# One half of a subtraction moved from VectorE to GpSimd, and one cast moved ahead on ScalarE, in a cross-attention stage

## The chip, the cores and the metric

The kernel runs on one core of a Trainium2 chip. The metric is the device time of one execution in microseconds (us). The engines are PE (TensorE), DVE (VectorE), ACT (ScalarE), POOL (GpSimd) and SP (SyncE, which only issues DMAs here). Each runs its own instructions in order and waits for others through semaphores.

## The reference, cut to what matters

The program is a small two-layer network with six residual blocks on `x` (8 sequences of 64 tokens, width 256). The change lies in the fourth block, a cross-attention with 16 heads of width 64 against a context of 1024 rows per sequence:

```python
def _L1_xattn_ref(query, key, value, w_q, w_k, w_v, w_o):
    scale = HEAD_DIM ** (-0.5)
    q = (query @ w_q).reshape(B, Q, HEADS, HEAD_DIM).transpose(0, 2, 1, 3)
    k = (key @ w_k).reshape(B, Kl, HEADS, HEAD_DIM).transpose(0, 2, 1, 3)
    v = (value @ w_v).reshape(B, Kl, HEADS, HEAD_DIM).transpose(0, 2, 1, 3)
    attn = jax.nn.softmax(jnp.einsum('bhqd,bhkd->bhqk', q, k) * scale, axis=-1)
    out = jnp.einsum('bhqk,bhkd->bhqd', attn, v)
    return out.transpose(0, 2, 1, 3).reshape(B, Q, HEADS * HEAD_DIM) @ w_o
x = x + _L1_xattn_ref(_layernorm(x), ctx_1024, ctx_1024, ...)
```

## The kernel before, in words

The stage is the second half of `xattn1`. The queries have been multiplied with `w_k` beforehand (`qc`), so scores are taken against the raw context and the attended rows are rows of the raw context; `w_v` and `w_o` are applied at the end. To keep fp32 accuracy each matmul operand is split into a high part (a cast to fp32r) and a low part (the value minus the high part), and `product3` (L182) issues three matmuls for each product.

Work goes by groups `G = 4b + g`: sequence (batch) b from 0 to 7, g from 0 to 3, 32 in all. A group holds two tiles n = 2G and 2G+1 of 128 rows (two heads of 64 queries) by 1024 keys. For each tile:
- PE: `pe_scores` (L1612), 12 matmuls of 512 columns into two PSUM banks. It waits until the exponential of the tile two before has been read.
- DVE: `dve_maximum` (L1600), the row maximum. ACT: `act_exponentials` (L1595). DVE: `dve_divide` (L1605), a reciprocal and a multiplication in place. DVE: `turn` (L1915), a transpose in blocks of 32 by 32.
- SP: `put` (L1772) writes the tile to DRAM, and `fetch` (L1779) reads it back as four DMAs in another layout into `pT_lo`. SP's order in a group is put(2G), put(2G+1), fetch(2G), fetch(2G+1). A fetch waits for its put to land and for the outputs of the group two before.
- ACT: `high` (L1858) casts the fetched tile into `pT_hi`. DVE: `low` (L1922) subtracts it in place, 128 x 1024.
- PE: `outputs` (L1970), 48 matmuls of 256 columns for the two tiles of a group, against `cN` (the keys). ACT copies the result out (`outputs`, L1862).

The steps are spread over groups by an order written out by hand on each engine. In the loop's pass for group G, PE does scores of G and outputs of G-2; ACT copies the outputs of G-3, does both exponentials of G and then `high` of both tiles of G-1; DVE does `low` of both tiles of G-2, then maxima, divides and transposes of G.

Once per batch, other work comes in. `keys` splits the context rows into `cN_hi` (ACT, L1851) and `cN_lo` (POOL, four pieces, L1824). `features` (ACT, L1844) and `pool_features` (POOL, L1592) do the same for the transposed context of the next batch. `queries` splits `qc` (ACT L1579, DVE L1584). SP issues `load_keys` (1 MB, after the fetches of g = 2) and `load_features` (1 MB, after those of g = 3). In the last batch the weight `w_o` takes the place of the keys and has its own semaphore.

After the last group PE does `values(0)`, `values(1)` (L1984, product with `w_v`), `outputs(30)`, `values(2)`, `values(3)`, then the first `project` products with `w_o`, `outputs(31)` and the rest.

Of the kernel before, what the change touches and what calls it, by code (L numbers as in the profile page):

```python
# [4 lines left out]
F32 = mybir.dt.float32  # L5
# [7 lines left out]
P = 128  # L13
# [47 lines left out]
class Core:  # L61
# [21 lines left out]
    def sem(self, name):  # L83
        s = self.nc.alloc_semaphore(name=name)
        self.sems.append(s)
        return s
# [1447 lines left out]
def xattn1(core, a, finished, early):  # L1534
# [7 lines left out]
    with ExitStack() as ctx:  # L1542
# [199 lines left out]
        with ExitStack() as inner:  # L1742
# [10 lines left out]
            n_hi, n_lo = sem("n_hi"), sem("n_lo")  # L1753
            turned_ready, rows_in = sem("turned_ready"), [sem(f"rows{i}_in") for i in range(2)]
            pT_in = [sem(f"pT{i}_in") for i in range(2)]
            hi_ready, lo_dve = sem("hi_ready"), sem("lo_dve")
            o_psum, o_read = sem("o_psum"), sem("o_read")
            o2 = [q[:].rearrange("p c n -> p (c n)").rearrange("p (r n) -> p r n", n=NT) for q in qb]
            wo2 = [t[:].rearrange("p c s -> p (c s)").rearrange("p (h d) -> p h d", d=D) for t in cT[0]]
            v_psum, oT_act, oT_dve = sem("v_psum"), sem("oT_act"), sem("oT_dve")  # L1760
            wo_in, wo_hi, wo_lo = sem("wo_in"), sem("wo_hi"), sem("wo_lo")
            y_psum, x_out, x_stats = sem("y_psum"), sem("x_out"), sem("x_stats")
            LAST = NG * B - 1
            groups = [(b, g) for b in range(B) for g in range(NG)]
# [5 lines left out]
            @block.sync  # L1770
            def _(sp):
                def put(n):  # L1772
                    sp.wait_ge(turned_ready, n + 1)
                    if n >= SLOTS:
                        sp.wait_ge(pT_in[n % 2], 64 * (n // 2 - 1))
                    sp.dma_start(rows[n % SLOTS, :, :], turned[:, n % 2, :, :].rearrange("p j w -> p (j w)")
                                 ).then_inc(rows_in[n % 2], 16)

                def fetch(n):  # L1779
                    G = n // 2  # L1780
                    sp.wait_ge(rows_in[n % 2], 16 * (n // 2 + 1))
                    if n >= 2:
                        sp.wait_ge(pT_in[n % 2], 64 * (n // 2))
                    if G >= 2:
                        sp.wait_ge(o_psum, 2 * G - 2)
                    for j in range(4):
                        sp.dma_start(pT_lo[G % 2][QD * j:QD * j + QD, n % 2, :, :].bitcast(F32),
                                     rows[n % SLOTS, :, S // 4 * j:S // 4 * (j + 1)].rearrange("(i k) w -> k i w", k=QD)
                                     ).then_inc(pT_in[n % 2], 16)

                sp.wait_ge(t_lo, 4)
                load_features(sp, 1)
                for b, g in groups:
                    G = NG * b + g
                    put(2 * G)
                    put(2 * G + 1)
                    fetch(2 * G)
                    fetch(2 * G + 1)
                    if g == 2:
                        sp.wait_ge(n_hi, 2 * b + 2)  # L1800
                        sp.wait_ge(n_lo, 4 * b + 4)
                        if b + 1 < B:
                            load_keys(sp, b + 1)
                        else:
                            sp.dma_start(wo, a["L1_xattn_w_o"].rearrange("(h p) o -> p h o", p=P)).then_inc(wo_in, 16)
                    if g == 3 and b + 1 < B:
                        sp.wait_ge(t_hi, 2 * b + 4)
                        sp.wait_ge(t_lo, 4 * b + 8)
                        if b + 2 < B:
                            load_features(sp, b + 2)  # L1810
                        else:
                            sp.dma_start(wv, a["L1_xattn_w_v"].rearrange("(c p) o -> p c o", p=P)).then_inc(v_in, 16)
                early.sync(sp)

            @block.gpsimd
            def _(pool):
                early.gpsimd()
                nc.clear_and_free_semaphores(prepared)

                def keys(b, c):  # L1820
                    for i in range(2):
                        ks, cols = slice(KM // 2 * i, KM // 2 * (i + 1)), slice(c * P, c * P + P)
                        pool.wait_ge(n_hi, 2 * b + c + 1)
                        nc.gpsimd.tensor_tensor(cN[1][:, ks, cols], raw[:, ks, cols], cN[0][:, ks, cols].bitcast(F32),  # L1824
                                                ALU.subtract).then_inc(n_lo, 1)

                keys(0, 0)
                keys(0, 1)
                for b in range(B):
                    if b >= 1:  # L1830
                        keys(b, 0)
                        keys(b, 1)
                    if b + 1 < B:
                        pool_features(pool, b + 1)
                pool.wait_ge(wo_hi, 1)
                nc.gpsimd.tensor_tensor(wo2[1], wo, wo2[0].bitcast(F32), ALU.subtract).then_inc(wo_lo, 1)

            @block.scalar
            def _(act):
# [39 lines left out]
                for b, g in groups[1:]:  # L1879
                    G = NG * b + g  # L1880
                    if G >= 3:
                        outputs(G - 3)
                    if g == 2:
                        if b >= 1:
                            keys(b, 1)
                        if b + 1 < B:
                            features(b + 1, 0)
                            features(b + 1, 1)
                    if g == 3 and b + 1 < B:
                        queries(b + 1, 0)  # L1890
                    if g == 0:
                        queries(b, 1)
                    exponentials(2 * G)
                    exponentials(2 * G + 1)
                    high(2 * G - 2)
                    if g == 1 and b >= 1:
                        keys(b, 0)
                    high(2 * G - 1)
                outputs(LAST - 2)
                act.wait_ge(wo_in, 16)  # L1900
                nc.scalar.copy(wo2[0], wo).then_inc(wo_hi, 1)
                attended(0)
                attended(1)
                high(2 * LAST)
# [9 lines left out]
            def _(dve):  # L1914
# [21 lines left out]
                for b, g in groups[1:]:  # L1936
                    G = NG * b + g
                    if G >= 2:
                        low(2 * G - 4)
                        low(2 * G - 3)  # L1940
                    if g == 3 and b + 1 < B:
                        dve_queries(dve, b + 1, 0)
                    if g == 0:
                        dve_queries(dve, b, 1)
                    for r in range(2):
                        dve_maximum(dve, b, 2 * g + r)
                    for r in range(2):
                        dve_divide(dve, b, 2 * g + r)
                        turn(2 * G + r)
                low(2 * LAST - 2)  # L1950
                low(2 * LAST - 1)
                rest(0)
                rest(1)
# [15 lines left out]
            def _(pe):  # L1969
                def outputs(G, c):  # L1970
                    b, g = G // NG, G % NG
                    pe.wait_ge(lo_dve, 2 * G + 2)
                    if G >= 2:
                        pe.wait_ge(o_read, G - 1)
                    for m in range(KM):
# [25 lines left out]
                for b, g in groups[1:]:  # L2001
# [3 lines left out]
                    if G >= 2:  # L2005
                        for c in range(DC):
                            outputs(G - 2, c)
                pe.wait_ge(v_in, 16)
                pe.wait_ge(exp_ready, HP * B)
                values(0)  # L2010
                values(1)
# [852 lines left out]
```

## Time and profile before

| | us |
|---|---|
| median of 3 runs | 969.79 (969.46 to 970.39) |
| the profiled execution's own time | 969.79 |
| its span, first to last instruction | 967.9 |
| PE busy | 915.0 (95%) |
| DVE busy | 632.5 (65%) |
| ACT busy | 499.4 (52%) |
| POOL busy | 194.2 (20%) |
| mean granted TensorE clock | 0.981 |

The profile is of one execution. The shares are averages over all stages; the touched stage runs from about 425 to about 808 us. Busy time of PE has modelled ends and overlaps between matmuls, so an idle PE is a sure sign of a wait, and a busy one says little of how well it is used.

### The profile page before, as it was taken

Reading aid. Unit: us, or ns where it says so; the run is one execution under the profiler, and the core shown is the slowest. Engines: PE = TensorE matmul, PEld = TensorE weight load, DVE = VectorE, ACT = ScalarE, POOL = GpSimd, SP = SyncE. Lnnn points to the kernel's source line nnn. Section 1 sums busy time; section 2 is a strip of 40 time slices with the busy share of each in tenths; the row PEclk is TensorE's granted clock in tenths of the full one; section 3 lists DMA queues with packets and bytes.
Section 4 is the critical chain, followed back from the end, with each engine's and each line's share of the span. In section 5 each row is a group of like instructions: output and inputs, shape, how many; then the busy total and the mean of one; then the engine's idle time right before and its main releaser. Section 6 shows DMA issues by size and latency. Waiting matters only on the chain. (4 is left out here: it accounts for less than half of the span.)

```text
span 967.9 us, 20204 instructions
## 1 busy us (share of the span) xinstructions
PE 915.0 (95%) x8260; PEld 748.3 (77%) x8260; DVE 632.5 (65%) x864; ACT 499.4 (52%) x716; POOL 194.2 (20%) x188
## 2 busy tenths in 40 slices
PE   8999999888989998979999999999999999998996
PEld 7888888756669996558999889998898877566554
DVE  5677776768634345569897989897979752376221
ACT  5777776543466663546464655655464441412331
POOL 2000000020224440322040413223140210421101
PEclk9999999899989999999999999999999999997998
DMA  5221110020213323238987888977878780899994
GB/s 156 73 69 49 49 49 5 3 66 9 60 45 96 88 77 124 50 107 229 259 204 235 224 239 209 252 212 225 225 232 232 226 246 4 266 340 258 332 327 126
DMA packets 103847, 151.91 MB, mean 157 GB/s; under 512 B 11009, under 2 KB 84434, under 8 KB 103762
## 3 DMA queue, kind: packets, MB, share of 16 engines
q1 hardware_dynamic: 102930, 148.35, 52.9%
q0 software_dynamic: 832, 2.36, 0.8%
q8 instruction: 62, 1.02, 0.4%
q14 instruction: 23, 0.19, 0.1%
HBM read 114.50 MB, written 36.18 MB: 156 GB/s over the span
## 5 line engine op out<-in xcount | busy, mean ns | idle before, releaser
L186 PE MATMUL ps<-f_pT_hi,f_cN_hi 128*128 128x256 f32 x512 | 146.1, 285 | 4.5 <-DVE f_pT_lo L1924 4.5
L186 PE MATMUL ps<-f_pT_lo,f_cN_hi 128*128 128x256 f32 x512 | 146.8, 287 | 0.0
L186 PE MATMUL ps<-f_pT_hi,f_cN_lo 128*128 128x256 f32 x512 | 145.3, 284 | 0.0
L445 DVE SCALAR_TENSOR_TENSOR a_u<-ps,a_floor,a_cap 128x1024 f32<-128x1024 f32 x64 | 79.2, 1280 | 48.5 <-PE ps L540 48.0
L186 PEld LDWEIGHTS ps<-f_pT_hi,f_cN_hi 128*128 128x128 f32 x512 | 96.4, 188 | 10.1 <-DVE f_pT_lo L1924 8.5
L1924 DVE TENSOR_TENSOR f_pT_lo<-f_pT_lo,f_pT_hi 128x1024 fp32r<-128x1024 f32 x64 | 82.7, 1314 | 30.9 <-ACT f_pT_hi L1860 30.8
L1860 ACT CAST f_pT_hi<-f_pT_lo 128x1024 fp32r<-128x1024 f32 x64 | 67.1, 1049 | 67.9 <-DMA f_pT_lo<-f_turned_rows 67.5
L186 PEld LDWEIGHTS ps<-f_pT_hi,f_cN_lo 128*128 128x128 f32 x512 | 97.9, 191 | 0.0
L186 PEld LDWEIGHTS ps<-f_pT_lo,f_cN_hi 128*128 128x128 f32 x512 | 96.5, 188 | 0.8
L1824 POOL TENSOR_TENSOR f_cN_lo<-e_raw,f_cN_hi 128x512 fp32r<-128x512 f32 x32 | 47.9, 1521 | 243.5 <-ACT f_cN_hi L1851 243.5
L356 ACT ACTIVATE a_pr<-a_u,a_nb 128x1024 f32<-128x1024 f32 x64 | 73.8, 1153 | 44.0 <-DVE a_u L445 42.8
L1597 ACT ACTIVATE xn<-ps,e_negmax 128x1024 f32<-128x1024 f32 x32 | 35.7, 1116 | 92.0 <-DVE e_negmax L1602 92.0
L1602 DVE TENSOR_REDUCE e_negmax<-ps 128x1 f32<-128x1024 f32 x64 | 76.0, 1215 | 6.7 <-PE ps L186 6.6
L186 PE MATMUL ps<-e_cT_hi,e_qb_hi 128*128 128x512 f32 (+1 forms) x160 | 61.4, 384 | 5.1 <-ACT xn L1597 2.6
L186 PE MATMUL ps<-e_cT_hi,e_qb_lo 128*128 128x512 f32 (+1 forms) x160 | 59.9, 374 | 0.0
L186 PE MATMUL ps<-e_cT_lo,e_qb_hi 128*128 128x512 f32 (+1 forms) x160 | 59.7, 373 | 0.0
L1041 POOL TENSOR_TENSOR d_w_lo<-d_w,d_w_hi 128x512 fp32r<-128x512 f32 x32 | 41.3, 1289 | 77.0 <-ACT d_w_hi L1068 77.0
L186 PE MATMUL ps<-f_cT_hi,e_qb_lo 128*128 128x512 f32 x128 | 50.5, 394 | 0.0
L186 PE MATMUL ps<-f_cT_lo,e_qb_hi 128*128 128x512 f32 x128 | 50.2, 392 | 0.0
L186 PE MATMUL ps<-f_cT_hi,e_qb_hi 128*128 128x512 f32 x128 | 49.8, 389 | 0.0
L1107 DVE TENSOR_TENSOR d_h_lo<-d_h,d_h_hi 128x512 fp32r<-128x512 f32 x32 | 23.9, 747 | 36.5 <-ACT d_h_hi L1088 36.5
L96 PE MATMUL ps<-ident 128*128 128x128 f32 x242 | 35.5, 311 | 8.4 <-PEq L2053 2.6
(412 smaller groups left out, 2193.9 us busy)
## 6 DMA issues: line engine op xcount, KB each, us to landing
f_turned_rows<-f_turned SPq DMA_DIRECT2D x64, 512.0 KB, 4.7
f_pT_lo<-f_turned_rows SPq DMA_DIRECT2D x256, 128.0 KB, 3.3
k_w<-in_L_ffn_W SPq DMA_DIRECT2D x30, 1024.0 KB, 14.5
a_ctxT<-in_ctxT SPq DMA_DIRECT2D x16, 512.0 KB, 4.7
d_w<-in_L_ffn_w SPq DMA_DIRECT2D x32, 256.0 KB, 2.7
e_raw<-in_ctxT SPq DMA_DIRECT2D x8, 1024.0 KB, 7.7
e_raw<-in_ctx SPq DMA_DIRECT2D x32, 256.0 KB, 6.3
k_b<-in_L_ffn_b SPq DMA_DIRECT2D x14, 256.0 KB, 11.6
```

The lines of the kernel that those rows point to most:

```text
L96: self.nc.tensor.matmul(self.bank(bank)[:, 0:P], self.ident[:], self.ident[:], start=True, stop=True)
L186: last = nc.tensor.matmul(out, a[i], b[j], start=start and n == 0, stop=stop and n == 2, skip_group_check=skip)
L356: A.activation(pr[:, n % NP, :], u[:, n % NU, :], ACT.Square, bias=nb[:], scale=HD ** -0.5).then_inc(p_ready, 1)
L445: V.scalar_tensor_tensor(u[:, n % NU, :].rearrange("p (r w) -> p r w", r=RT), core.psum[:, 0:2048].rearrange("p (r w) -> p r w", r=RT)[:, ...
L1041: self.c.nc.gpsimd.tensor_tensor(lo[:], raw[:], hi[:].bitcast(F32), ALU.subtract).then_inc(self.lo[i], 1)
L1107: V.tensor_tensor(self.hp[1][:, f % self.RG, :], self.h[:, f % self.RH, :], self.hp[0][:, f % self.RG, :].bitcast(F32), ALU.subtract).then ...
L1597: nc.scalar.activation(pr[p % NPR], core.ps[p % 2][:], ACT.Exp, bias=negmax[:, p:p + 1], accum_out=total[:, p:p + 1]).then_inc(exp_ready, 1)
L1602: nc.vector.tensor_reduce(negmax[:, p:p + 1], core.ps[p % 2][:], AX, ALU.max, negate=True).then_inc(max_ready, 1)
L1824: nc.gpsimd.tensor_tensor(cN[1][:, ks, cols], raw[:, ks, cols], cN[0][:, ks, cols].bitcast(F32), ALU.subtract).then_inc(n_lo, 1)
L1860: nc.scalar.copy(moved(pT_hi, n), moved(pT_lo, n).bitcast(F32)).then_inc(hi_ready, 1)
L1924: nc.vector.tensor_tensor(moved(pT_lo, n), moved(pT_lo, n).bitcast(F32), moved(pT_hi, n).bitcast(F32), ALU.subtract).then_inc(lo_dve, 1)
```

## The change

Of the two `low` subtractions of a group, that of the even tile goes to POOL, with its own semaphore `lo_pool`, in the pass for the group after (one pass earlier in the order than on DVE), but for the last even tile, which stays on DVE. POOL's two `keys` pieces and the features are placed around it. On ACT, `high(2G-2)` now stands between the two exponentials of a group. PE's outputs wait for both semaphores. The load of `w_o` shares the semaphore `v_in` with that of `w_v`, and both ACT's cast of `w_o`, which now stands ahead of the copy of the outputs of group 29, and `values(0)` on PE wait until both weights are there.

```diff
@@ -1753,12 +1753,12 @@
             n_hi, n_lo = sem("n_hi"), sem("n_lo")
             turned_ready, rows_in = sem("turned_ready"), [sem(f"rows{i}_in") for i in range(2)]
             pT_in = [sem(f"pT{i}_in") for i in range(2)]
-            hi_ready, lo_dve = sem("hi_ready"), sem("lo_dve")
+            hi_ready, lo_pool, lo_dve = sem("hi_ready"), sem("lo_pool"), sem("lo_dve")
             o_psum, o_read = sem("o_psum"), sem("o_read")
             o2 = [q[:].rearrange("p c n -> p (c n)").rearrange("p (r n) -> p r n", n=NT) for q in qb]
             wo2 = [t[:].rearrange("p c s -> p (c s)").rearrange("p (h d) -> p h d", d=D) for t in cT[0]]
             v_psum, oT_act, oT_dve = sem("v_psum"), sem("oT_act"), sem("oT_dve")
-            wo_in, wo_hi, wo_lo = sem("wo_in"), sem("wo_hi"), sem("wo_lo")
+            wo_hi, wo_lo = sem("wo_hi"), sem("wo_lo")
             y_psum, x_out, x_stats = sem("y_psum"), sem("x_out"), sem("x_stats")
             LAST = NG * B - 1
             groups = [(b, g) for b in range(B) for g in range(NG)]
@@ -1802,7 +1802,7 @@
                         if b + 1 < B:
                             load_keys(sp, b + 1)
                         else:
-                            sp.dma_start(wo, a["L1_xattn_w_o"].rearrange("(h p) o -> p h o", p=P)).then_inc(wo_in, 16)
+                            sp.dma_start(wo, a["L1_xattn_w_o"].rearrange("(h p) o -> p h o", p=P)).then_inc(v_in, 16)
                     if g == 3 and b + 1 < B:
                         sp.wait_ge(t_hi, 2 * b + 4)
                         sp.wait_ge(t_lo, 4 * b + 8)
@@ -1824,13 +1824,22 @@
                         nc.gpsimd.tensor_tensor(cN[1][:, ks, cols], raw[:, ks, cols], cN[0][:, ks, cols].bitcast(F32),
                                                 ALU.subtract).then_inc(n_lo, 1)
 
+                def low(n):
+                    pool.wait_ge(hi_ready, n + 1)
+                    nc.gpsimd.tensor_tensor(moved(pT_lo, n), moved(pT_lo, n).bitcast(F32), moved(pT_hi, n).bitcast(F32),
+                                            ALU.subtract).then_inc(lo_pool, 1)
+
                 keys(0, 0)
                 keys(0, 1)
-                for b in range(B):
-                    if b >= 1:
+                for b, g in groups:
+                    G = NG * b + g
+                    if g == 2 and b >= 1:
+                        keys(b, 1)
+                    if G >= 1:
+                        low(2 * G - 2)
+                    if g == 1 and b >= 1:
                         keys(b, 0)
-                        keys(b, 1)
-                    if b + 1 < B:
+                    if g == 2 and b + 1 < B:
                         pool_features(pool, b + 1)
                 pool.wait_ge(wo_hi, 1)
                 nc.gpsimd.tensor_tensor(wo2[1], wo, wo2[0].bitcast(F32), ALU.subtract).then_inc(wo_lo, 1)
@@ -1891,14 +1900,14 @@
                     if g == 0:
                         queries(b, 1)
                     exponentials(2 * G)
+                    high(2 * G - 2)
                     exponentials(2 * G + 1)
-                    high(2 * G - 2)
                     if g == 1 and b >= 1:
                         keys(b, 0)
                     high(2 * G - 1)
+                act.wait_ge(v_in, 32)
+                nc.scalar.copy(wo2[0], wo).then_inc(wo_hi, 1)
                 outputs(LAST - 2)
-                act.wait_ge(wo_in, 16)
-                nc.scalar.copy(wo2[0], wo).then_inc(wo_hi, 1)
                 attended(0)
                 attended(1)
                 high(2 * LAST)
@@ -1936,7 +1945,6 @@
                 for b, g in groups[1:]:
                     G = NG * b + g
                     if G >= 2:
-                        low(2 * G - 4)
                         low(2 * G - 3)
                     if g == 3 and b + 1 < B:
                         dve_queries(dve, b + 1, 0)
@@ -1947,7 +1955,6 @@
                     for r in range(2):
                         dve_divide(dve, b, 2 * g + r)
                         turn(2 * G + r)
-                low(2 * LAST - 2)
                 low(2 * LAST - 1)
                 rest(0)
                 rest(1)
@@ -1969,7 +1976,8 @@
             def _(pe):
                 def outputs(G, c):
                     b, g = G // NG, G % NG
-                    pe.wait_ge(lo_dve, 2 * G + 2)
+                    pe.wait_ge(lo_pool, min(G + 1, LAST))
+                    pe.wait_ge(lo_dve, G + 1 + G // LAST)
                     if G >= 2:
                         pe.wait_ge(o_read, G - 1)
                     for m in range(KM):
@@ -2005,7 +2013,7 @@
                     if G >= 2:
                         for c in range(DC):
                             outputs(G - 2, c)
-                pe.wait_ge(v_in, 16)
+                pe.wait_ge(v_in, 32)
                 pe.wait_ge(exp_ready, HP * B)
                 values(0)
                 values(1)
```

## Rows read from the trace of the kernel before

**Rows 1.** Windows, most of the stage: PE, PEld, DVE, ACT, POOL busy; PEclk, DMA, GB/s.
```profile
541.00:776.00 235.00, 232.59 (x1464) 209.73 (x1463) 203.34 (x216) 124.79 (x169) 56.36 (x38) 1.00 0.83 229
```

**Rows 2.** Waits of the stage, 430 to 810 us: total us, times, longest.
```profile
ACT f_pT_hi L1860 <- DMA f_pT_lo<-f_turned_rows: 67.5, 43, 5.5
DVE f_pT_lo L1924 <- ACT f_pT_hi L1860: 30.8, 23, 3.8
...
PEld ps L186 <- DVE f_pT_lo L1924: 8.5, 10, 1.8
...
PE ps L186 <- DVE f_pT_lo L1924: 4.5, 8, 1.4
```

**Rows 3.** Windows between fetches of groups 10 to 14, columns as before.
```profile
542.80:557.10 14.30, 14.04 (x85) 12.28 (x84) 13.82 (x15) 5.75 (x8) 0.61 (x1) 1.00 1.01 257
557.10:569.80 12.70, 12.70 (x85) 11.71 (x84) 11.07 (x14) 6.13 (x9) 0.00 (x0) 1.00 0.86 248
569.80:578.00 8.20, 8.20 (x55) 7.54 (x54) 5.39 (x9) 4.34 (x6) 1.48 (x2) 1.00 0.79 243
578.00:589.20 11.20, 10.77 (x71) 9.56 (x69) 10.72 (x10) 9.10 (x12) 10.30 (x7) 1.00 0.54 154
```

**Rows 4.** Timeline of SP, 519 to 592 us: start, duration, instruction.
```profile
524.24 2.87 SPq L1787 DMA_DIRECT2D f_pT_lo<-f_turned_rows  x5
...
542.83 4.28 SPq L1787 DMA_DIRECT2D f_pT_lo<-f_turned_rows  x8
547.21 1.85 SPq L1570 DMA_DIRECT2D e_raw<-in_ctx  x4
...
569.83 3.98 SPq L1787 DMA_DIRECT2D f_pT_lo<-f_turned_rows  x8
```

**Rows 5.** Timeline of DVE, 430 to 446 us.
```profile
433.94 0.75 DVE L1610 TENSOR_SCALAR xn<-xn,e_total 128x1024 f32<-128x1024 f32 x1
434.80 1.25 DVE L1919 STREAM_TRANSPOSE f_turned<-xn 128x1024 f32<-128x1024 f32 x1
...
438.18 1.22 DVE L1924 TENSOR_TENSOR f_pT_lo<-f_pT_lo,f_pT_hi 128x1024 fp32r<-128x1024 f32 x1
```

**Rows 6.** Groups by line, POOL: a subtraction of the same shape.
```profile
L1653 POOL TENSOR_TENSOR e_wk_lo<-e_wk,e_wk_hi 128x1024 fp32r<-128x1024 f32 x2 | 4.7, 2356 | 20.8 <-ACT e_wk_hi L1678 20.8
```

**Rows 7.** Timeline of DVE, 482 to 489.5 us.
```profile
484.35 2.37 DVE L1924 TENSOR_TENSOR f_pT_lo<-f_pT_lo,f_pT_hi 128x1024 fp32r<-128x1024 f32 x1 [1.14 <-ACT f_pT_hi L1860]
```

**Rows 8.** Timeline of POOL, 482 to 489.5 us.
```profile
482.98 2.66 POOL L1824 TENSOR_TENSOR f_cN_lo<-e_raw,f_cN_hi 128x512 fp32r<-128x512 f32 x2 [35.86 <-ACT f_cN_hi L1851]
```

**Rows 9.** Timeline of ACT, 519 to 540 us.
```profile
529.22 1.05 ACT L1860 CAST f_pT_hi<-f_pT_lo 128x1024 fp32r<-128x1024 f32 x1 [5.45 <-DMA f_pT_lo<-f_turned_rows]
```

**Rows 10.** Timeline of ACT, 430 to 441 us.
```profile
432.50 1.11 ACT L1597 ACTIVATE xn<-ps,e_negmax 128x1024 f32<-128x1024 f32 x1 [4.31 <-DVE e_negmax L1602]
...
437.10 1.05 ACT L1860 CAST f_pT_hi<-f_pT_lo 128x1024 fp32r<-128x1024 f32 x1 [2.26 <-DMA f_pT_lo<-f_turned_rows]
```

**Rows 11.** Line 1787, 588.9 to 591.5 us: one fetch that follows a put.
```profile
L1787 SPq DMA_DIRECT2D f_pT_lo<-f_turned_rows x4: 303/418/781, 589.2 to 591.3; - x4
...
DMA to landing us min/median/max: 3.4/3.5/3.8
```

**Rows 12.** Timeline of SP, 430 to 456 us.
```profile
440.44 3.64 SPq L1787 DMA_DIRECT2D f_pT_lo<-f_turned_rows  x8
...
449.98 4.29 SPq L1787 DMA_DIRECT2D f_pT_lo<-f_turned_rows  x8
```

**Rows 13.** Timeline of SP, 770 to 792 us.
```profile
772.29 4.43 SPq L1787 DMA_DIRECT2D f_pT_lo<-f_turned_rows  x8
776.82 0.40 SPq L1805 DMA_DIRECT2D e_raw<-in_L_xattn_w_o  x1
```

**Rows 14.** Timeline of PE, 780.9 to 790 us: the first values.
```profile
781.43 3.71 PE L1991 MATMUL ps<-e_qc,e_raw 128*64 128x512 f32 x16
```

**Rows 15.** Timeline of ACT, 776 to 808 us.
```profile
784.75 1.91 ACT L1901 CAST e_cT_hi<-e_raw 128x2048 fp32r<-128x2048 f32 x1 [2.11 <-DMA e_raw<-in_L_xattn_w_o]
```

## The prediction, made before the changed kernel was run

> **What bounds the kernel now.** I read the page first (its shares are in the table above), then the windows and the waits of the stage that the diff touches, then the timelines of its engines. In the touched stage (L1742 to L2041, 425 to 808 us) PE is the busy one: 232.59 of 235 us between 541 and 776, while DVE has 203 and POOL 56 [rows 1]. It waits very little: 8.5 us of weight loads and 4.5 us of matmuls for `f_pT_lo` [rows 2]. If every one of these waits went, the gain would be 5 to 8 us. Behind PE stand two slower things that the reader should see. ACT waits 67.5 us, 43 times, for the fetched `pT_lo` [rows 2]: the fetches arrive late. And the four groups of one batch take 14.3, 12.7, 8.2 and 11.2 us from fetch to fetch, 46.4 together, with the DMA share at 1.01 and 0.86 in the first two and 0.79 and 0.54 in the others [rows 3]. The first two carry a 1 MB load each (keys, features) between the fetches, as the `e_raw` issue shows [rows 4]. So DMA falls behind PE while it loads, and catches up in the two groups without a load. Over the whole stage a batch takes 46.0 us: the fetch of group 2 is issued at 449.98 [rows 12], that of group 30 at 772.29 [rows 13], 322.3 us for seven batches. PE without its idle time would need at most 46.0 × 232.59 / 235 = 45.5 of them. So the pipeline is within 1 us a batch of PE's own pace and has a small reserve of DMA time in its two short groups.
>
> **The change, part by part.**
>
> *The half of `low` that moves to POOL.* 31 of DVE's 64 subtractions leave DVE. One takes DVE 1.22 us [rows 5], so it is relieved of about 1.2 us a group. The nearest POOL row, a subtraction of the same shape, takes 2.36 us [rows 6]. POOL has room: it starts when the cast `high(2G-2)` ends and finishes before `low(2G-1)` on DVE. By duration alone this is worth nothing on the path and takes away part of the PE waits, at most those 5 to 8 us.
>
> *What POOL's subtraction does to DVE.* When a DVE subtraction met two POOL ones in a row, it took 2.37 us instead of 1.22: it began at 484.35 [rows 7], the second POOL one ended at 482.98 + 2.66 = 485.64 [rows 8], and DVE ended 1.1 us later. DVE waits out the running POOL instruction. In the new order the POOL subtraction starts about 1.1 us after `high` starts and ends at 3.45. The divide of the second tile wants to start at 1.0 + 1.44 = 2.45 (below) and so waits until 3.45. It is 0.75 us [rows 5]; I let it end 0.6 us after POOL, as its start overlaps by some 0.1 us (the 1.1 of 1.22 above). Price: about 0.85 us. The bounds are 0 and 2.36, and I take the value near the row.
> The Trainium skill, GPSIMD Engine Reference, "Key points", says that POOL shares its SBUF interfaces with VectorE, with contention for two-port modes and for two SBUF inputs, and "Engine selection" there says that two-input elementwise work is about twice as slow on POOL. The trace agrees, with 2.36 against 1.22 us. Without the contention the loop below would be 10.45 us instead of 11.3.
>
> *`high(2G-2)` ahead of `exponentials(2G+1)` on ACT.* This is the edit that decides. ACT runs in order, and `high(2G-2)` waits for a DMA. Before, ACT ran both exponentials and then waited: one such cast began at 529.22 after 5.45 us in which ACT sat idle, waiting for its fetch [rows 9]. Now that wait, and the cast, stand ahead of the second exponential. Behind it are queued, on DVE, the reciprocal, divide and transpose of tile 2G+1 and then `low(2G-1)` and the next maxima; on SP, `put(2G+1)`, and behind that, in order, `fetch(2G)`. `high(2G)` of the next group waits for that fetch. This closes a loop that takes one group per turn. Before, the loop ran over two.
> The length of the loop from a fetch that has landed:
> - cast 1.0 us until the next ACT instruction starts (1.05 long [rows 10]).
> - the exponential starts at 432.50 [rows 10] and its divide at 433.94 [rows 5]: 1.44; sum 2.45. With the POOL wait the divide ends at 4.05.
> - the transpose starts 0.1 later and takes 1.25 [rows 5]: 5.4, and the put is issued.
> - the fetch is issued 0.4 to 0.5 us after the put (a put is 0.34 long), and its four parts are started in about 2.0 us and land 3.5 us after their issue [rows 11]: 5.5. Sum 11.3 us.
>
> Now the four steps of a batch. In the two load groups DMA itself is the limit, and a later second put doesn't change the landing of the first, for which the fetch waits: 14.3 and 12.7 stay. In the third (from 569.83 [rows 4], 8.2 us [rows 3]) the fetch that opens it is issued with no fresh put in front and lands in about 5.0 us (issued at 524.24 [rows 4], its cast at 529.22 [rows 9]), and then 5.4 + 0.4 follow: 10.8. In the fourth the loop gives 11.3 against 11.2. The batch becomes 49.1 against 46.4, thus +2.7. The average batch of 46.0 is 0.4 shorter, in its short groups or its long ones; I take 3.0 a batch. There are seven such pairs of short groups: 21 us. PE can't hide this, since its own 45.5 is shorter; DMA's catching up was the only reserve.
>
> *The start of the stage.* The first cast waits until 437.10 [rows 10]; now `put(3)` comes at 442.5 and the second fetch at 442.9 instead of 440.44 [rows 12], landing at 448.4; the third fetch is then issued at 454.2 instead of 449.98 [rows 12]: +4.2 us.
>
> *The end of the stage.* `values(0)` now waits for both weights. It began at 781.43 [rows 14]; `w_o`, issued at 776.82 [rows 13], had landed only at 784.75, when ACT's cast of it began [rows 15]. That is 3.3 us of wait, on PE, ahead of `outputs(30)`, which followed at once. That ACT casts `w_o` before `outputs(29)` costs 1.9 us of ACT beside PE's 3.7 us of `values`, and its POOL half (4.6 us) is wanted only after two more blocks of PE: nothing. As load, wait and the following passes keep their distance from the last fetches, which are late too, I count +3.
>
> *`keys` spread over two places, features behind `low` on POOL, a high wait on another semaphore.* The key subtractions (1.3 us each) can lengthen `low(2G-1)` in one group of four by up to 1.3 us; PE waits for the fetch loop there anyway: nothing, with 0 and 7 × 1.3 = 9 us as bounds.
>
> Sum: 4.2 + 21 + 3 = 28.2 us. The profiled execution took 969.79 us itself (span 967.9), the same as the median of three: 998 us. The stage's PE waits of 5 us are inside the 46.0, so they are not taken off again.
>
> **The rivals.**
> - *Loop without the contention* (DVE slips its divide in first, or the casts come earlier): loop 10.45, third step 9.95, fourth 10.45; the batch grows from 46.4 to 47.4 in the batch shown, on average by 1.3, 9 in seven, with 3.3 at the start and 3 at the end: 985 us. For it: the divide and the POOL subtraction start within 1.3 us of each other, and which comes first hangs on small latencies; against it: [rows 7, 8].
> - *The load groups hide it.* The DMA queue may shorten its load steps (14.3, 12.7) because it gets fewer overlapping puts. If they shrink by 1.5 us each, the batch stays at 46.0 and only start and end remain: 977 us. Against it: a share of 1.01 leaves nothing to shrink in the first.
> - *Faster: DVE was the bound.* DVE is busy 13.82 of 14.3 us in the first window [rows 3] and PE's waits all name DVE's `f_pT_lo` [rows 2]. With half of them on POOL, `low` is done early and the 5 to 6 us of waits go: 964 us. It decides if the fetch has landed by the end of the first exponential, since then the cast delays nothing but 1 us. For it: in two groups of four (those of the third and fourth window) ACT hardly waits; against it: 43 of 64 casts waited, up to 5.5 us.
> - *No change:* both effects cancel, 968 to 972.
>
> **How the numbers follow.** The forecast (994 to 1004 by the bounds of contention and keys) gets 0.58, the loop without contention 0.16, the hidden one 0.09, faster 0.11, no change 0.06. From the cases: slower by over 0.2% 0.83, within 0.2% 0.06, faster 0.11; 0.2% is about what a measurement of this kernel can tell from no change. The range runs from 976 to 1007 us and leaves out the faster and the unchanged cases.
>
> **What the profile after would show.** Right: in ACT's timeline the second exponential starts 1.0 us behind the first cast; SP's second put comes 5 to 6 us after that cast's start and the fetch right behind it; from fetch to fetch the third group takes near 10.8 us instead of 8.2 and a batch 49; PE waits in every batch for `f_pT_lo` or `xnT`; divides of over 1.5 us; PE idle 3 us ahead of `values(0)`. Wrong: ACT's wait for fetches below 30 us in total, a batch of 46 us or less, or load groups that get shorter. If PE idles less than 5 us in the stage, the time is near 965.

## The result, and the profile after

The changed kernel takes 1002.3 us (median, 995.3 to 1004.4), against 970.1 us for the kernel before on the same chip (four executions; the 969.8 of the table above is of three of them): a ratio of 1.030, with a 95% interval of 1.023 to 1.037. It is slower by about 30 us. The profiled execution took 992.0 us itself, with a span of 990.0, so the profile has 22.1 us of it to show (990.0 against 967.9). The changed kernel spreads more from execution to execution (992 to 1004) than one profile can tell of.

The first view is that of the windows between the fetches of groups 10 to 14 in the changed kernel, the same groups as in [rows 3] (window, then its length, then busy time of PE, PEld, DVE, ACT and POOL with counts, then PEclk, DMA share, GB/s).

```profile
546.20:560.20 14.00, 14.00 (x88) 12.66 (x87) 13.52 (x13) 5.74 (x8) 7.44 (x4) 1.00 1.01 262
560.20:571.60 11.40, 10.94 (x69) 9.63 (x68) 8.79 (x10) 4.89 (x7) 2.42 (x1) 1.00 0.88 253
571.60:583.40 11.80, 11.35 (x72) 10.02 (x71) 7.79 (x9) 7.15 (x10) 4.82 (x3) 1.00 0.53 160
583.40:594.60 11.20, 9.47 (x58) 9.12 (x59) 9.62 (x10) 7.36 (x10) 8.76 (x6) 0.85 0.69 189
```

The third step, in which the kernel before caught up in 8.2 us, now takes 11.8, and DMA is busy for 0.53 of it instead of 0.79: it has time and nothing to do. This third step is the longest of the seven in the stage (10.4 to 11.8). The batch takes 48.4 us instead of 46.4. Over the seven batches from group 2 to group 30 the four steps average 13.9, 12.1, 10.7 and 11.3 us (before: 14.2, 13.0, 8.2 and 10.6), worked out from the times at which SP issues the fetches.

One turn of the loop, in the timelines of ACT, DVE, POOL and SP of the changed kernel (start, duration, instruction, idle time before it). On ACT the first exponential, the cast that waits for its fetch, and now behind it the second exponential:

```profile
572.57 1.12 ACT L1597 ACTIVATE xn<-ps,e_negmax 128x1024 f32<-128x1024 f32 x1 [3.87 <-DVE e_negmax L1602]
...
577.45 1.05 ACT L1869 CAST f_pT_hi<-f_pT_lo 128x1024 fp32r<-128x1024 f32 x1 [3.67 <-DMA f_pT_lo<-f_turned_rows]
578.41 1.12 ACT L1597 ACTIVATE xnT<-ps,e_negmax 128x1024 f32<-128x1024 f32 x1
```

On POOL and on DVE:

```profile
578.58 2.43 POOL L1829 TENSOR_TENSOR f_pT_lo<-f_pT_lo,f_pT_hi 128x1024 fp32r<-128x1024 f32 x1 [10.24 <-ACT f_pT_hi L1869]
```

```profile
579.64 0.16 DVE L1608 RECIPROCAL e_total<-e_total 128x1 f32<-128x1 f32 x1 [3.53 <-ACT xnT L1597]
579.84 1.72 DVE L1610 TENSOR_SCALAR xnT<-xnT,e_total 128x1024 f32<-128x1024 f32 x1
581.66 1.25 DVE L1928 STREAM_TRANSPOSE f_turned<-xnT 128x1024 f32<-128x1024 f32 x1
```

On SP the two puts (merged into one row, the second ends at 576.29 + 6.98 = 583.27) and the fetch right behind them:

```profile
576.29 6.98 SPq L1776 DMA_DIRECT2D f_turned_rows<-f_turned  x2
583.38 4.28 SPq L1787 DMA_DIRECT2D f_pT_lo<-f_turned_rows  x8
```

The reader sees the loop whole. DVE sat idle for 3.5 us until the exponential came. The divide of 0.75 us takes 1.72, as it ends 0.55 us after POOL's subtraction (578.58 + 2.43 = 581.01). The second put comes 5.5 us after the start of the cast and the fetch 5.9. SP's own waits over the stage show how the fetch hangs on the second put (who waited for whom: total, times, longest), first before, then after:

```profile
SPq L1787 <- DMA f_turned_rows<-f_turned: 94.5, 30, 7.9
SPq L1776 <- DVE f_turned L1919: 93.8, 47, 5.1
```

```profile
SPq L1776 <- DVE f_turned L1928: 165.2, 55, 6.2
SPq L1787 <- DMA f_turned_rows<-f_turned: 29.8, 30, 2.7
```

The puts (L1776) now wait 165.2 us for DVE's transposed tile instead of 93.8, and the fetches (L1787) wait only 29.8 us for a put to land instead of 94.5: when SP comes to a fetch, it has mostly just been held by the second put.

The waits of the other engines in the stage say the same:

```profile
ACT f_pT_hi L1869 <- DMA f_pT_lo<-f_turned_rows: 64.4, 42, 4.4
DVE e_total L1608 <- ACT xnT L1597: 51.2, 24, 4.3
PEld ps L186 <- issue: 29.7, 21, 3.0
...
PE ps L186 <- issue: 10.0, 12, 1.4
PE ps L186 <- DVE f_pT_lo L1933: 8.0, 4, 2.4
```

ACT waits for fetches as long as before (67.5 us in [rows 2]), but these waits now stand ahead of an exponential, and DVE waits 51.2 us for it. PE's rows of `issue` and `f_pT_lo` stand where the 4.5 us of [rows 2] stood; before the first matmul of the outputs of a group it waits for two semaphores, and one of them is put down to nothing that the profile shows. In all PE stands idle for 20.4 us of the 377 between 441 and 818 us; before, it was 5.2 of the 367 between 441 and 808.

At the end of the stage PE waits for `w_o`; the row is from PE's timeline, the windows below it are those of the two stretches behind the wait:

```profile
801.04 1.98 PE L1999 MATMUL ps<-e_qc,e_raw 128*64 128x512 f32 x4 [3.53 <-DMA e_raw<-in_L_xattn_w_o]
```

```profile
800.00:807.00 7.00, 5.96 (x14) 1.88 (x16) 0.93 (x2) 2.97 (x3) 4.01 (x1) 0.52 0.73 213
807.00:814.00 7.00, 7.00 (x54) 6.08 (x52) 1.92 (x2) 1.75 (x3) 0.50 (x1) 0.99 0.98 289
```

The wait is 3.5 us, and right behind it the granted clock is 0.52, close to the lower of its two levels (1.2 of 2.4 GHz): the two `values` took 6.6 us to the next block instead of 3.6 (781.43 to 785.07 before).

So the 22.1 us of the profiled executions add up. The stages ahead of this one were 2.9 us shorter in this execution. From the first maximum of group 1 to the fetch of group 2: 4.3 us more. From there to the fetch of group 30: 336.9 us against 322.3, 14.6 more. From that fetch to the start of the last outputs (818.85 against 796.25): 30.6 against 24.0, 6.6 more. The rest 0.5 less.

### The profile page after: what moved, and what is told of

The parts are those of the page before. It is cut to its first block and busy times, and to the rows that moved or that the text cites. A ratio compares the mean times of both kernels' runs of the same rounds, so it can differ in the third digit from the quotient of the medians.

```text
span 990.0 us, 20220 instructions
## 1 busy us (share of the span) xinstructions
PE 917.6 (93%) x8260; PEld 746.3 (75%) x8260; DVE 632.6 (64%) x833; ACT 498.3 (50%) x716; POOL 282.3 (29%) x219
## 3 DMA queue, kind: packets, MB, share of 16 engines
q0 software_dynamic: 832, 2.36, 0.8%
## 5 line engine op out<-in xcount | busy, mean ns | idle before, releaser
L1829 POOL TENSOR_TENSOR f_pT_lo<-f_pT_lo,f_pT_hi 128x1024 fp32r<-128x1024 f32 x31 | 74.7, 2408 | 197.5 <-ACT f_pT_hi L1869 197.5
L1933 DVE TENSOR_TENSOR f_pT_lo<-f_pT_lo,f_pT_hi 128x1024 fp32r<-128x1024 f32 x33 | 53.6, 1623 | 5.0 <-ACT f_pT_hi L1869 5.0
L1610 DVE TENSOR_SCALAR xnT<-xnT,e_total 128x1024 f32<-128x1024 f32 x32 | 53.3, 1666 | 1.1
L1824 POOL TENSOR_TENSOR f_cN_lo<-e_raw,f_cN_hi 128x512 fp32r<-128x512 f32 x32 | 50.7, 1616 | 0.8 <-ACT f_cN_hi L1860 0.8
```

Of the source, the lines that this page charges most:

```text
L1610: nc.vector.tensor_scalar(pr[p % NPR], pr[p % NPR], total[:, p:p + 1], None, ALU.mult).then_inc(p_ready, 1)
L1829: nc.gpsimd.tensor_tensor(moved(pT_lo, n), moved(pT_lo, n).bitcast(F32), moved(pT_hi, n).bitcast(F32), ALU.subtract).then_inc(lo_pool, 1)
L1933: nc.vector.tensor_tensor(moved(pT_lo, n), moved(pT_lo, n).bitcast(F32), moved(pT_hi, n).bitcast(F32), ALU.subtract).then_inc(lo_dve, 1)
```

## The experiments

Theory A is that of the forecast: the cast and its wait ahead of the second exponential close a loop of one group a turn through SP's queue, and it takes away the short steps in which DMA caught up. Theory B: POOL's subtraction is what costs, since DVE's divides wait for it. Theory C: DVE's relief is a gain that something hides. Each ratio below is to the kernel before, run beside it, with a 95% interval.

**The parts alone.** POOL's half with ACT's order and the end of before:

```diff
                     exponentials(2 * G)
-                    high(2 * G - 2)
                     exponentials(2 * G + 1)
+                    high(2 * G - 2)
...
-                act.wait_ge(v_in, 32)
-                nc.scalar.copy(wo2[0], wo).then_inc(wo_hi, 1)
                 outputs(LAST - 2)
+                act.wait_ge(wo_in, 16)
+                nc.scalar.copy(wo2[0], wo).then_inc(wo_hi, 1)
...
-                pe.wait_ge(v_in, 32)
+                pe.wait_ge(v_in, 16)
```

> The changed kernel with ACT's order of before (both exponentials, then high(2G-2)) and the end of the stage of before; what is left of the change is the half of low on POOL. Theory A (the cast and its wait for the fetch ahead of the second exponential close a loop of one group a turn): the loop is open again, the short steps of the batch return to 8 to 9 and 10 to 11 us, and the time is 965 to 974 us, with PE waits of the kernel before partly gone. Theory B (POOL's subtraction is what costs, since DVE's divides wait for it): the time stays above 985 us. Theory C (DVE was the bound, its relief is a gain that the order hides): below 966 us.

Measured: 974.0 us, ratio 1.006 (1.003 to 1.009). The steps of a batch are back at 14.2, 12.4, 8.1 and 11.4 us. The loop is gone, and with it most of the cost, which is what A had set (965 to 974 us). B, which asked for more than 985 us, isn't the main cost. C falls too: moving half of the subtractions off DVE is a loss, of 6 us.

The reverse, the kernel before with ACT's order alone:

```diff
                     exponentials(2 * G)
-                    exponentials(2 * G + 1)
                     high(2 * G - 2)
+                    exponentials(2 * G + 1)
```

> The kernel before with one edit: high(2G-2) between the two exponentials on ACT; all of low on DVE. Theory A: the loop closes without POOL's share of it (about 10.45 us a turn by the rows, 0.85 less than with it); third step of a batch near 10.0, fourth near 10.5, batch 47.4, time 980 to 988 us. Theory B: within 3 us of the kernel before, 970 us.

Measured: 989.8 us, ratio 1.019 (1.013 to 1.024). The steps average 14.0, 12.8, 9.9 and 11.6 us, a batch 48.3. The one line that puts the cast ahead of the second exponential carries about 18 of the 30 us. That is 2 us above the range that A had set. The row of PE's waits:

```profile
PE ps L186 <- DVE f_pT_lo L1924: 14.6, 8, 2.6
```

That is PE waiting for the same tile as in [rows 2], 14.6 us instead of 4.5. The third step came out as expected (9.9 for 10.0), the fourth 1 us longer (11.6 for 10.5). Here both subtractions are still DVE's and follow the late transpose; that this is the reason was not tested.

The end of the stage alone:

```diff
-                            sp.dma_start(wo, ...).then_inc(wo_in, 16)
+                            sp.dma_start(wo, ...).then_inc(v_in, 16)
...
+                act.wait_ge(v_in, 32)
+                nc.scalar.copy(wo2[0], wo).then_inc(wo_hi, 1)
                 outputs(LAST - 2)
-                act.wait_ge(wo_in, 16)
-                nc.scalar.copy(wo2[0], wo).then_inc(wo_hi, 1)
...
-                pe.wait_ge(v_in, 16)
+                pe.wait_ge(v_in, 32)
```

> The kernel before with the edits of the end alone: w_o on the semaphore of w_v, values(0) on PE waits for both, ACT casts w_o ahead of the outputs of group 29. If PE's wait for w_o costs as the prediction has it: plus 3.3 us, 973 us, with PE idle 3 us or so ahead of L1991. If something hides it: 970 us.

Measured: 969.8 us, ratio 1.0025 (0.9991 to 1.0060), which can't be told from nothing, nor from the 3.3 us expected. The profile shows the wait itself, but of 1.2 us only:

```profile
781.64 3.70 PE L1991 MATMUL ps<-e_qc,e_raw 128*64 128x512 f32 x16 [1.22 <-DMA e_raw<-in_L_xattn_w_o]
```

And the changed kernel with the old end:

> The changed kernel with the end of the stage of before. By the prediction 3 us less than the changed kernel, 997 to 1000 us. If the parts don't add (the late casts of the last groups come to be what PE waits for), less than 1.5 us.

Measured: 995.9 us, ratio 1.027 (1.023 to 1.032), beside 1.030 of the changed kernel: 3 us, by two intervals that overlap. The three parts alone add up to 2.8% of 3.0%. In this run's profile the batch was 50.1 us long, against 48.1 in the profile of the changed kernel, with the same loop in both; two profiles of nearly one order differ by 14 us over the stage.

**What POOL's subtraction costs.** POOL's half is cut to 16 of 1024 columns, in the changed kernel and then in the first experiment. In the other columns of the even tiles the subtraction is left out.

```diff
-                    nc.gpsimd.tensor_tensor(moved(pT_lo, n), moved(pT_lo, n).bitcast(F32), moved(pT_hi, n).bitcast(F32),
+                    nc.gpsimd.tensor_tensor(moved(pT_lo, n)[:, 0:16], moved(pT_lo, n)[:, 0:16].bitcast(F32), moved(pT_hi, n)[:, 0:16].bitcast(F32),
```

> The changed kernel with POOL's half of low cut to 16 of its 1024 columns (the low parts of the even tiles are left wrong): DVE keeps its relief and POOL no longer holds up its divides. By the prediction's loop 0.85 us less a turn: third step 10.0, fourth 10.4, 6 to 10 us less than the changed kernel, 985 to 995 us. If POOL's wait is the main cost (theory B): near 970 us. If it is none: the same as the changed kernel, 996 us or more.

Measured: 986.9 us, ratio 1.021 (1.016 to 1.025), about 9 us less than the changed kernel. The windows between the fetches of groups 12, 13 and 14:

```profile
578.20:588.60 10.40, 8.63 (x47) 7.22 (x46) 4.14 (x6) 4.99 (x7) 2.05 (x3) 0.92 0.56 156
588.60:598.80 10.20, 10.20 (x66) 9.32 (x65) 8.14 (x10) 8.11 (x11) 8.12 (x7) 0.92 0.75 207
```

The two steps of the loop average 9.7 and 10.5 us, where 10.0 and 10.4 were expected. DVE's second divide shows the difference (group by line: busy, mean ns), first in the changed kernel, then with 16 columns:

```profile
L1610 DVE TENSOR_SCALAR xnT<-xnT,e_total 128x1024 f32<-128x1024 f32 x32 | 53.3, 1666 | 1.1
```

```profile
L1610 DVE TENSOR_SCALAR xnT<-xnT,e_total 128x1024 f32<-128x1024 f32 x32 | 25.1, 783 | 1.1
```

> Run e1 (POOL's half with ACT's order and the end of before) with the same cut to 16 columns. It isolates what DVE's relief is worth with nothing against it: by the prediction's first part up to 5 us of PE's waits, 963 to 967 us. If it comes out as the kernel before, the relief is worth nothing, and the 6 us of e1 are POOL's hold on DVE alone.

Measured: 965.6 us, ratio 0.999 (0.996 to 1.002). DVE has 38 us less to do in the stage (31 subtractions of 1.22 us) and no gain shows. The interval leaves room for one of 0.45%, about 4 us, and no more. In the order of before, too, the whole subtraction on POOL holds up the second divide. Its line in the first experiment (shortest, median, longest in ns):

```profile
L1610 DVE TENSOR_SCALAR xnT<-xnT,e_total x32: 752/1953/2931, 430.1 to 781.5; 128x1024 f32<-128x1024 f32 x32
```

The median is 1953 ns, against 750 for the divide of [rows 5]. That goes with the 6 us of that experiment, which the cut to 16 columns takes away. Where on the path they arise was not found: its average batch, 46.05 us, is that of the kernel before.

**The link on SP's queue.** The changed kernel and the kernel before, each with one swap:

```diff
-                    put(2 * G + 1)
                     fetch(2 * G)
+                    put(2 * G + 1)
```

> The changed kernel with one swap on SP: fetch(2G) is issued ahead of put(2G+1). ACT's order and POOL's half stay. Theory A needs the link from put(2G+1) to fetch(2G) on SP's queue: without it high(2G) no longer waits for the second exponential of the group before, the third step of a batch falls below 10 us, and the time falls by 8 us or more, to 978 to 992 us. If the cost is anything in ACT's or DVE's order alone (theory B among them), the swap brings nothing: 994 us or more. What speaks against A's gain: the put now stands behind the fetch's wait for the outputs of the group two before.

> The kernel before with the same swap. There the loop spans two groups, so nothing is to be opened; if the late fetches are what PE's 5 us of waits come from, 963 to 967 us; if the put that is held back costs as much, 968 to 976 us. The difference to the run above shows the worth of the link in the changed kernel alone.

Measured: 1040.7 us for the changed kernel (ratio 1.075, 1.069 to 1.082) and 1045.1 us for the one before (1.080, 1.074 to 1.087). Both expectations missed by far. The swap holds the second put back behind a fetch that waits for the first put to land; this is the row of SP's waits in the kernel before with the swap:

```profile
SPq L1787 <- DMA f_turned_rows<-f_turned: 262.2, 64, 9.1
```

It makes a second and worse serial chain, put, landing, fetch, put, landing, fetch, so this pair doesn't settle the link. What speaks for it is SP's waits in the first section; no run opened this link alone. Where this chain sets the pace, the changed kernel is no slower than the one before (the intervals overlap): its 30 us are no fixed price of its edits, they come from what waits for what.

**DMA's reserve.** Both kernels with the loads of keys and features for all batches but the first cut to 16 columns; the scores of these batches are taken against old context.

```diff
-            sp.dma_start(rawT[:], a["ctxT"][b, :, :]...).then_inc(t_in, 16)
+            n = S if b == 0 else 16
+            sp.dma_start(rawT[:, :, 0:n], a["ctxT"][b, :, 0:n]...).then_inc(t_in, 16)
...
+                n = D if b == 0 else 16
+                sp.dma_start(raw[QD * j:QD * j + QD, :, 0:n], a["ctx"]...).then_inc(n_in, 16)
```

> The changed kernel, in which the loads of features and keys for all batches but the first bring 16 columns only (64 to 128 KB instead of 1 MB; the scores of these batches are taken against old context). Theory A with DMA's catching up as the lost reserve: without the loads nothing has to be caught up; every step is about 11.3 us, PE's own pace, and the time is 968 to 978 us, with at most 10 us more than the kernel before with the same small loads. If every turn of the loop or every POOL subtraction costs by itself, the two differ by 20 us or more.

> The kernel before with the same small loads (same part left out). A batch is PE's own 45.3 us instead of 46.1: 5 us less than the kernel before, 962 to 965 us.

Measured: 984.1 us (1.016, 1.011 to 1.021) and 962.0 us (0.995, 0.992 to 0.998). The kernel before gains 5 us as expected. The changed one gains some 14 and stays 22 us behind, not 10. Windows between fetches of groups 10 to 14, first of the changed kernel, then of the one before, both with small loads:

```profile
546.90:559.10 12.20, 12.20 (x78) 11.06 (x77) 11.72 (x11) 5.62 (x8) 7.52 (x4) 1.00 0.66 179
559.10:570.30 11.20, 11.20 (x73) 10.25 (x72) 9.78 (x11) 4.89 (x7) 2.40 (x1) 1.00 0.70 189
570.30:581.60 11.30, 11.30 (x74) 10.31 (x73) 8.61 (x10) 7.07 (x10) 4.74 (x3) 1.00 0.66 187
581.60:593.10 11.50, 11.11 (x72) 9.88 (x71) 9.75 (x10) 7.34 (x10) 8.90 (x6) 1.00 0.67 184
```

```profile
542.00:552.30 10.30, 10.30 (x70) 9.51 (x69) 9.82 (x12) 4.98 (x8) 0.00 (x0) 1.00 0.82 212
552.30:562.70 10.40, 10.40 (x70) 9.58 (x69) 9.90 (x12) 5.46 (x8) 0.00 (x0) 1.00 0.75 203
562.70:574.00 11.30, 11.30 (x74) 10.31 (x73) 8.79 (x11) 5.82 (x9) 1.61 (x2) 1.00 0.65 187
574.00:588.50 14.50, 14.50 (x88) 12.94 (x87) 13.14 (x12) 8.98 (x12) 10.84 (x7) 1.00 0.59 172
```

In the first, DMA is at 0.7 throughout and nothing has to be caught up, yet no step shown is shorter than 11.2 us. In the second the steps run from 10.3 to 14.5 us, and PE has no idle time in the seven batches: 45.0 us each, against 46.6 in the first. A quarter of 45.0 is 11.25, so PE's own pace and the 11.3 us of the forecast's loop can't be told apart by the length of a step. PE's waits tell them apart: ahead of outputs the first kernel has 10 waits put down to `issue`, 8.6 us together, where the second has a single one, of 0.8.

The expectation took the price to be DMA's catching up alone, with at most 10 us between the two kernels, and had set 20 us or more as the sign that every turn of the loop or every POOL subtraction costs by itself. It came out at 22, so DMA's catching up alone isn't the price. The two profiles place the rest: 3.7 us more from the first maximum of group 1 to the fetch of group 2, 11.2 in the seven batches (1.6 each), and 5.0 from the fetch of group 30 to the last outputs. The expectation had left out the start and the end, but the seven batches alone are more than its 10 us.

Of the 1.6 us a batch, the first step has about half: it takes 12.1 us on average, 0.85 above PE's pace, where the others are mostly 11.1 to 11.6. ACT's rows of the one shown:

```profile
552.09 1.12 ACT L1599 ACTIVATE xn<-ps,e_negmax 128x1024 f32<-128x1024 f32 x1 [6.17 <-DVE e_negmax L1604]
553.19 1.04 ACT L1871 CAST f_pT_hi<-f_pT_lo 128x1024 fp32r<-128x1024 f32 x1
```

The cast didn't wait for its fetch there. It stood behind the first exponential, which waited 6.17 us for a late maximum, as the next experiment describes it. That a loop of one group also keeps groups from running ahead of each other, as they do in the second view, is argued from its uneven steps and not shown by a run of its own.

**The order on POOL.** In the step after g = 2 DVE's subtractions ran beside POOL's features. DVE's timeline of the changed kernel:

```profile
498.15 2.23 DVE L1933 TENSOR_TENSOR f_pT_lo<-f_pT_lo,f_pT_hi 128x1024 fp32r<-128x1024 f32 x1
500.30 2.31 DVE L1584 TENSOR_TENSOR e_qb_lo<-e_qc,e_qb_hi 128x1024 fp32r<-128x1024 f32 x1
502.53 2.34 DVE L1602 TENSOR_REDUCE e_negmax<-ps 128x1 f32<-128x1024 f32 x2
```

Both subtractions take 1 us more than the 1.22 of [rows 5], and the maximum comes late by it. The changed kernel with POOL's features ahead of `low(2G-2)` in g = 2:

> The changed kernel with POOL's features of g = 2 ahead of low(2G-2) instead of behind it. In the changed kernel they run beside low(2G-1) and the query subtraction on DVE, which take 2.2 and 2.3 us there instead of 1.2, and the first maximum of g = 3 comes 2 us late. If this collision is a part of the cost of its own: 3 to 7 us less than the changed kernel, 995 to 999 us. If the loop through the fetches sets the time alone, or if low(2G-2) behind the features becomes late in turn: the same as the changed kernel, 1000 to 1004 us.

Measured: 995.8 us beside 966.5, ratio 1.032 (1.029 to 1.036). By the ratio it is no faster than the changed kernel (1.030). The interval of the changed kernel is wide (1.023 to 1.037), so the lower end of the expected 3 to 7 us isn't ruled out. The late maximum belongs to the first load step, where DMA is at its limit; that this hides it is likely and not shown.

**A version that might beat both.** The kernel before with its context loads spread:

```diff
                         if b + 1 < B:
-                            load_keys(sp, b + 1)
+                            load_keys(sp, b + 1, (0, 1))
...
+                    if g == 0 and 1 <= b < B - 1:
+                        load_half(sp, b + 1, 1)
                     if g == 3 and b + 1 < B:
+                        load_keys(sp, b + 1, (2, 3))
...
-                            load_features(sp, b + 2)
+                            load_half(sp, b + 2, 0)
```

> The kernel before with its context loads spread: half of the keys after the fetches of g = 2, the other half after those of g = 3, features one half at g = 3 and one at g = 0 of the next batch. The amounts stay. If the late fetches behind 1 MB loads are what PE's waits in the kernel before come from (the run with small loads gained 5 us), the steps of a batch even out (about 12, 13, 10, 10) and the time is 962 to 967 us, faster than both kernels. If the number of bytes and not their place is the limit: 967 to 971 us.

Measured: 966.5 us, ratio 1.000 (0.997 to 1.003). The steps do even out, to 11.4, 12.8, 10.1 and 10.8 us, and the batch in the profile is 45.1 us instead of 46.0, but the time shows nothing of it. The kernel before was not beaten.

## Why the prediction was right or wrong, point by point

- *What bounds the kernel*: right that DVE isn't the bound. Its relief shows no gain (965.6 us beside 966.7), and the small loads, which left 0.8 of PE's 4.5 us of waits for `f_pT_lo`, gained 5 us.
- *DMA's catching up was the only reserve*: missed. With small loads nothing has to be caught up, and the changed kernel was still 22 us behind. The loop costs PE waits of its own in every batch, and so do the start and the end.
- *The POOL subtraction*: 2.36 us forecast, 2.43 in the turn shown. DVE's divide was to end 0.6 us behind it and ended 0.55 behind. The price in the loop, 0.85 us a turn, is borne out by the run with 16 columns: third step 1.0 shorter, fourth 0.8. The whole subtraction costs 9 us with the new order and 6 us without it. The Trainium skill (GPSIMD Engine Reference, "Key points") says that GpSimd shares its SBUF interfaces with VectorE, and the run agrees: the divide took 1.72 us beside POOL's subtraction and 0.75 alone. But the prediction's first part took the duration alone as worth nothing or a little gain; alone it is a loss.
- *The cast ahead of the second exponential*: right in kind and size. Forecast 10.8 and 11.3 us for the two steps, measured 10.7 and 11.3 on average. In the third step shown the cast came 5.9 us after its fetch was issued and not 5.0, which makes it 11.8. Alone the order gives 1.9%.
- *The load steps stay*: missed in the profiled execution. There the second load step went from 13.0 to 12.1 and the first from 14.2 to 13.9, which gave back 1.1 of 3.2 us a batch; seven batches took 14.6 us more instead of 21. Load groups that get shorter were one of the prediction's own signs of being wrong. In the profile of the run with the old end they stayed (14.2 and 13.4), and the batch was 50.1 us. Which of the two an execution takes was not found; the spread from 992 to 1004 us may come from it, which no profile shows.
- *The start*: 4.2 forecast, 4.3 measured.
- *The end*: mis-sized. 3 us forecast, 6.6 measured: the wait was as forecast (3.5 us), but what follows it ran at half the clock. Alone, in the old order, the wait was 1.2 us and not 3.3.
- *Keys and features on POOL*: no cost shows (the run with features first gained nothing), though the collision is there in the profile. The place of the key subtractions had no run of its own.
- The rivals: the faster one and the unchanged one are out. That without contention (985 us) is what the run with 16 columns gives, 987 us. That in which the load groups hide the loop was true in part.

The sum of the terms was 28 us. The profiled execution has 22, the median of the timed ones 32. The forecast of 998 us lies 4 us under the measured 1002. Part of that is luck: in the profiled execution the batches came out 6 us below their term and the end 4 us above its own, and what the slower executions have on top has no profile to place it.

## What to carry to other kernels

On an in-order engine, a wait for a transfer must not stand ahead of work on which that same chain of transfers depends. Count how many steps of the pipeline one turn of such a loop spans: going from two to one can take away all slack at once, though no engine gets more to do. Moving work off a busy engine needn't gain anything: here PE's few waits all named DVE's tile, DVE was relieved of 38 us, and no gain showed. On top, POOL's subtraction held up DVE's divides.

## What the runs showed of the hardware that I had not expected

Some waits of PE had a second price. In PE's timeline of the changed kernel a matmul of 256 columns starts every 0.12 us, but not behind a wait of 2.2 us:

```profile
582.56 0.40 PE L186 MATMUL ps<-f_cT_hi,e_qb_lo 128*128 128x512 f32 x1
585.13 0.43 PE L186 MATMUL ps<-f_pT_hi,f_cN_hi 128*128 128x256 f32 x1 [2.18 <-DVE f_pT_lo L1933]
585.36 0.42 PE L186 MATMUL ps<-f_pT_lo,f_cN_hi 128*128 128x256 f32 x1
585.57 0.41 PE L186 MATMUL ps<-f_pT_hi,f_cN_lo 128*128 128x256 f32 x1
```

They start every 0.21 us, and the window around them has a granted clock of 0.66:

```profile
584.00:588.00 4.00, 2.87 (x14) 2.90 (x15) 3.76 (x5) 2.02 (x3) 3.40 (x2) 0.66 1.01 266
```

So for a few microseconds the clock was at its lower level of 1.2 GHz instead of 2.4. The same came behind the wait for `w_o` (0.52). A wait of this length doesn't always do it. Behind one of 2.40 us the starts stay 0.12 us apart:

```profile
730.11 0.36 PE L186 MATMUL ps<-f_pT_hi,f_cN_hi 128*128 128x256 f32 x1 [2.40 <-DVE f_pT_lo L1933]
730.31 0.29 PE L186 MATMUL ps<-f_pT_lo,f_cN_hi 128*128 128x256 f32 x1
730.43 0.28 PE L186 MATMUL ps<-f_pT_hi,f_cN_lo 128*128 128x256 f32 x1
```

Behind the third such wait, of 2.30 us at 778.77, they are 0.12 apart for the first microsecond and 0.21 after it. What decides between the cases was not found. From 441 to 808 us the granted clock of the kernel before is 1.00; from 441 to 818 that of the changed one is 0.98. A stall that reaches PE can thus be paid twice, and an estimate that adds up waits alone can come out short: here by 3 us at the end of the stage.
